# The first layer's groups are ranked two at a time instead of four at a time

### Which function is being tuned?

```python
x = x + _L0_gnn_ref(_layernorm(x), adj, W, a)     # masked softmax attention, elu
x = x + _L0_ffn_ref(_layernorm(x), ...)           # 8 experts, the best 2 of each node, gelu
x = x + _L1_gnn_ref(_layernorm(x), adj, W, a)     # masked softmax attention, relu
x = x + _L1_ffn_ref(_layernorm(x), ...)           # 32 experts, the best 1 of each node, relu
```

### What was edited?

The first layer's batches become 16 of two groups; before, they were seven of four and two of two. The functions stay the same: `route0`, the rank matmuls, the tanh, `places` and the scatters run once for each batch, with tiles half as wide for what were batches of four.

```diff
-BATCH = ([(4 * b, 4) for b in range(NG // 4 - 1)] + [(NG - 4, 2), (NG - 2, 2)], [(2 * b, 2) for b in range(NG // 2)])
+BATCH = [[(2 * b, 2) for b in range(NG // 2)] for l in range(2)]
```

### Where does the old version spend its time?

The page is one execution under the profiler, slowest core; times in us unless marked ns, Lnnn a source line. Parts: engine busy times, 40 slices in busy tenths (PEclk is TensorE's granted clock), DMA queues, the critical chain, the costliest instruction groups (busy, mean ns, idle before and its releaser), DMA issues. The chain is left out here.

```text
span 1275.9 us, 27063 instructions
## 1 busy us (share of the span) xinstructions
PE 1019.4 (80%) x7111; PEld 886.6 (69%) x7111; DVE 721.8 (57%) x3178; ACT 691.5 (54%) x2250; POOL 745.6 (58%) x910
## 2 busy tenths in 40 slices
PE   2777888787625999999999958989888518899981
PEld 2566777676515999999999947777777416677761
DVE  3378787787762555555555427988898622222220
ACT  1577878777602555555555548878788303323330
POOL 2123777676673444444444412888888845777776
PEclk9989988888756999999999969999999756655655
DMA  8022432115036676766666320222221166666650
GB/s 190 1 75 80 130 108 78 53 57 126 31 93 166 176 198 183 185 187 187 184 182 188 104 58 26 75 68 68 66 71 44 39 139 152 166 168 169 164 155 11
DMA packets 173796, 146.76 MB, mean 115 GB/s; under 512 B 29074, under 2 KB 144764, under 8 KB 173648
## 3 DMA queue, kind: packets, MB, share of 16 engines
q1 hardware_dynamic: 151312, 108.99, 33.6%
q0 software_dynamic: 18304, 34.15, 7.9%
q10 hardware_dynamic: 4032, 1.89, 0.7%
HBM read 96.61 MB, written 52.24 MB: 117 GB/s over the span
## 5 line engine op out<-in xcount | busy, mean ns | idle before, releaser
L399 POOL DMA_INDIRECT xs<-stag,dst x256 | 261.3, 1021 | 100.6 <-issue 68.7
L871 ACT ACTIVATE hT<-bank,wt 128x128 f32<-128x128 f32 x624 | 178.5, 369 | 171.4 <-PE bank L1058 146.1
L430 POOL DMA_INDIRECT x2d<-ob,xi x156 | 152.5, 978 | 192.0 <-DVE ob L766 185.0
L437 POOL DMA_INDIRECT out<-oq,xq x160 | 159.7, 998 | 72.9 <-issue 43.9
L1058 PE MATMUL bank<-w2s,hT 128*128 x1248 | 190.9, 288 | 0.0
L1043 PE MATMUL bank<-xnT,wt 128*128 128x128 f32 x1248 | 167.1, 277 | 0.0
L1058 PEld LDWEIGHTS bank<-w2s,hT 128*128 128x128 f32 x1248 | 164.3, 192 | 3.9
L1043 PEld LDWEIGHTS bank<-xnT,wt 128*128 128x128 f32 x1248 | 153.8, 194 | 0.1
L757 DVE COPY xnT<-bank 128x128 f32<-128x128 f32 x156 | 45.5, 292 | 152.3 <-PE bank L1035 147.7
L880 ACT ACTIVATE xnqT<-bank 128x512 f32<-128x512 f32 x40 | 23.9, 597 | 169.9 <-PE bank L937 166.0
L843 ACT ACTIVATE xs_<-xb,rA 128x128 f32<-128x128 f32 x256 | 84.4, 438 | 48.0 <-issue 47.9
(11 more groups left out here) (202 smaller groups left out, 2253.0 us busy)
## 6 DMA issues: line engine op xcount, KB each, us to landing
wt<-wpd SPq DMA_DIRECT2D x156, 258.0 KB
vq<-vpd SPq DMA_DIRECT2D x160, 80.5 KB
xq<-xs SPq DMA_DIRECT2D x160, 66.0 KB
xi<-xs SPq DMA_DIRECT2D x156, 66.0 KB
xb<-in_x SPq DMA_DIRECT2D x32, 256.0 KB, 3.1
xb<-x2d SPq DMA_DIRECT2D x32, 256.0 KB, 2.9
wpd<-w1c SPq DMA_DIRECT2D x56, 129.0 KB
xs<-stag,dst POOLq DMA_INDIRECT x256, 2.5
```

The costliest lines, as they stand in the source:

```text
L399: pool.indirect_dma_start(out=xs[l], out_offset=bass.IndirectOffsetOnAxis(ap=dst[b % 2][:, c:c + 1], axis=0), in_=stag[s][:, q, :], in_off ...
L430: pool.indirect_dma_start(out=x2d, out_offset=bass.IndirectOffsetOnAxis(ap=xi[t % NXI][:, ID:ID + 1].bitcast(U32), axis=0), in_=ob[t % NO] ...
L437: pool.indirect_dma_start(out=orow, out_offset=bass.IndirectOffsetOnAxis(ap=xq[j % NXQ][:, q, ID:ID + 1].bitcast(U32), axis=0), in_=oq[j % ...
L871: last = act.activation(hT[t % 2][:, j, :], HID[t % 2][:, j, :], ACT.Gelu, bias=wt[t % NW][:, c:c + 1])
```

### How fast was the old version?

| what | value |
|---|---|
| time, median of 3 | 1273.01 us (1272.28 to 1275.38) |
| the profiled execution | 1277.77 us, its span 1275.9 us |
| PE busy in the span | 1019.4 us (80%) |
| DVE busy | 721.8 us (57%) |
| ACT busy | 691.5 us (54%) |
| POOL busy | 745.6 us (58%) |
| 250 to 300 us, within the first graph layer | PE 40.83, DVE 41.17, ACT 42.24, POOL 38.72 us busy of 50 |
| 350 to 400 us, its end | PE 10.57, DVE 22.00, ACT 3.36, POOL 31.88 us busy of 50 |

### What was expected?

No engine is full in the first graph layer; the order of handoffs sets the pace. Pairs cost about 8 us, the layer's end returns about 10, net about -2: 1271 us, range 1258 to 1288.

### Did it help?

Run time went up by 0.91%.

The kernel took 1287.91 us (median of 10 runs, 1281.5 to 1290.74), the one before 1275.73 us beside it (1271.51 to 1280.95): a ratio of 1.0091, 95% interval 1.0069 to 1.0113. It is slower by about 12 us. The profiled execution has a span of 1286.8 us, 10.9 more than before.

The account below looks back on a forecast made before the run.

Parts of the forecast that it names:

- the chain of handoffs passes twice through VectorE for each batch: First graph layer: VectorE ranks, then places, about 23 us for both steps per four groups; the change doubles these visits.
- The price of a pair: First graph layer: two groups take 10.3 + 1.3 + 1.1 + 5.4 + 1.1 = 19.2 us, so 38.4 for four groups.
- The price of four groups before: First graph layer, kernel before: four groups take 37.2 us on average, by the starts of the places.
- 8 us for seven fours: First graph layer: 38.4 us instead of 37.2 for each four groups costs about 8 us in all.
- The 10 us at the end: Layer's end, GpSimd's scatters: two of eight waiting groups, about 5.1 us each, are gone earlier, about 10 us less.
- The strongest slower way: First graph layer: a pair takes 20.5 us, costing 26 us less 10, 1289 us; slower in general had chance 0.34.
- TensorE's clock: Rival in the tripled-search test: lower clock or ScalarE handoff sets the pair's 20.5 us, under 10 us more; no chance given.

### Why was the prediction wrong?

The prediction was 1271 us, no change that stands out; measured were 1287.91 us against 1275.73, slower by 0.9%. Below, a four is a batch of four groups and a pair one of two; each engine's program goes through the layer in steps, one group a step. In one step of each batch VectorE ranks (from the row maxima of the scores to the one-hot of the expert pairs); in the next it computes the places, for which it waits until ScalarE's tanh.

The main cause is VectorE's work. Each batch goes through 24 VectorE instructions in a row, 20 to rank and 4 to place, and half the data does not halve their time: one of them took 225 instead of 291 ns, the ranking of two groups 4.30 us instead of 5.29 for four. Ranking four groups as two pairs thus takes 2 x 4.30 - 5.29 = 3.3 us more, and the whole cycle of four groups grew from 37.7 to 41.0 us. (The places add about 0.4 us, and VectorE's idle time in the cycle went from 6.5 to 6.1 us.) Seven more batches are 168 more instructions and 21.4 us more of VectorE's busy time (743.2 against 721.8). Its waits for the tanh and for TensorE's scores cost time too, but nearly the same in both kernels: 45.1 us before and 42.1 after, between 100 and 400 us.

That the work is paid for, and does not fit into idle time, was shown by loading it: in a ranking step VectorE has no pause, and with a search of four ranking instructions done three times over, the kernel with pairs became 36 us slower and the one with fours 24.5, so that the distance between them grew from 12 to 22.5 us, with 33 and 22 us of instructions added.

Point by point:

- **That the chain of handoffs passes twice through VectorE for each batch** was right: both steps are seen in the trace, one without a pause and one with the wait for the tanh.
- **The price of a pair, added up as 19.2 us, was the term that failed.** It took 20.49. The parts were 10.3 us from the maxima to the end of the one-hot (predicted 10.3); then 1.74 until TensorE could turn (transpose) the attention weights (predicted 1.3 for the ranks: these were done in less, but the turn waited for VectorE's next maxima and weights); 1.15 for the turn (1.1); 5.83 from ScalarE's copy of the turned weights to the start of the tanh (5.4); 0.39 for the handoff of the tanh to VectorE, which the sum had left out; and 1.11 for the rest of the places (1.1).
- **The price of four groups before, 37.2 us, was taken too low.** It came from the starts of the places from the first batch to the seventh, and the last of these intervals (34.9 us) lies where the layer already drains; five fours in the steady part, between the maxima at 123.51 and 311.99, take 37.7 each. Two pairs are 41.0, so 3.3 us more for each four, not 1.2. The forecast was 8 us for seven fours. The first four groups cost nothing (their places start at 122.88 us in both kernels), and still the places of groups 26 and 27 were done 18.2 us later than those of 24 to 27 before. With the first six fours in pairs and the end as before, the kernel took 1296.98 us, 19.5 more than before.
- **The 10 us at the end came true, at 9.3**: with pairs everywhere the last scatter ends 34.5 us after the places of groups 26 and 27, and not 43.8 after those of 24 to 27. But a condition was missed. With pairs for the last four alone the time was 1279.01 us against 1277.49, no difference, since GpSimd's program sends one group a step and a batch of four in front holds back those behind it. By the program, the gain comes from every scatter at the end leaving two steps earlier.
- **The strongest slower way** was a pair of 20.5 us and 1289 us, by VectorE's fixed costs and the full wait for the tanh, with no quiet step (neither ranking nor places) to recover in. The pair took 20.49 us. That the time came so near was in part luck: it counted 26 us more in the layer, where 18.2 were seen, and it started from 1273 us, not 1275.73. Of its two reasons the fixed costs held; the tanh did not explain the loss: with the tanh moved to the start of ScalarE's step, pairs took 1262.0 us and fours 1249.83, 12.2 us apart as without it. The longer waits for the tanh only took the place of the waits in the quiet steps.

In the profiled executions the sum thus is: the last big places 18.2 us later, 9.3 given back behind them, so the last scatter 8.9 and the mixture's first load 9.3 us later; 1.6 more appear behind that load, and the spans differ by 10.9.

TensorE's clock is the rival that was not tried alone. Its granted clock from 110 to 330 us was 0.84 of full speed with pairs and 0.90 with fours. What it costs can be read from rows, since the kernel before has the same ranks at both levels, with a granted clock of 1.00 from 263 to 267 us and 0.57 from 300 to 304:

```profile
263.58 1.80 PE L1001 MATMUL bank<-oh,onesb 128*128 128x448 bf16 x16
...
300.35 3.38 PE L1001 MATMUL bank<-oh,onesb 128*128 128x448 bf16 x16
```

The step with the tanh took 10.37 us in the first case and 12.02 in the second, and three of the five fours were like the second: about 1.0 us for each four. With pairs the turn took 1.11 us in every such step, against 0.64 to 0.68 behind a four's ranks, and ScalarE came to the tanh 5.83 instead of 5.45 us after the copy, as it waited for the next turn: about 0.8 us for each pair, 1.6 to 1.7 for four groups. By this estimate the cycle of four groups would have grown by about 2.6 us instead of 3.3 with the clock at its higher level throughout; no run holds the clock fixed, so the size of its part stays open.

### What carries over to other kernels?

Splitting a batch pays for itself only if the work of a batch shrinks with it: read the time of the same instructions at both sizes from the profile first, and set the smaller time by its number of visits against the larger by its own (here 2 x 4.30 against 5.29 us for each four groups). Where one engine waits in several places of a cycle, sum its idle time over the whole cycle, since a wait that doubles may only swallow another; if the idle time is the same in both kernels, its work is the suspect, and loading that work shows whether it is paid for. A gain at the end of a stage must be traced through the program order of the engine that ends it, here the scatters' one group a step.

### What did the runs show of the hardware?

- A VectorE instruction of the ranking on 128x64 fp32 took 225 ns, on 128x128 291 ns, and those on 128x8 and 128x16 159 to 176 ns, but for one of 207. By the first two an element costs about 1 ns and the fixed part is about 159 ns: at 64 elements a row, seven tenths of the time.
- At the lower of TensorE's two clock levels (1.2 GHz of 2.4, granted 0.57 from 300 to 304 us) the 16 rank matmuls of a four took 3.38 us, at the higher (1.00 from 263 to 267 us) 1.80. In the kernel after, where the level was 0.58 from 299 to 303 us, every turn of the weights from 104 to 320 us took 1.11 to 1.12 us, against 0.63 to 0.68 for most of those before.
- The early tanh, one instruction of 0.35 us moved within ScalarE's program, took 27 us off the kernel with batches of four (0.9788, 0.9769 to 0.9808), about 10 more than the 17 expected. In it TensorE's granted clock was 0.94 from 110 to 300 us, the ranks of five fours in a row took 1.80 to 1.81 us, and four groups took 33.65 us instead of 37.7; whether the clock rose as cause or as effect was not tried.
- GpSimd issued an indirect scatter of 128 rows every 1.27 us at the layer's end, 0.96 us each and 0.30 between two, in the four kernels whose ends are shown here; eight groups of four scatters in a row therefore keep the next stage waiting some 40 us.
